# VectorE's order in pairs, and two of POOL's groups rounded and split, in a DLRM tower with a compressed interaction network

**Profiler page.** One profiled execution on the slowest core, in us unless ns is written; L12 is line 12 of the kernel. 1 busy time (PEld: TensorE's weight loads), 2 busy tenths in 40 slices (PEclk: granted clock), 3 DMA queues, 4 the chain that ended last, 5 costly groups with the idle time before them and its releaser, 6 DMA issues.

```text
span 627.2 us, 7360 instructions
## 1 busy us (share of the span) xinstructions
PE 611.2 (97%) x2042; PEld 383.4 (61%) x2042; DVE 553.0 (88%) x505; ACT 345.0 (55%) x445; POOL 516.0 (82%) x324
## 2 busy tenths in 40 slices
PE   4899999999999999999999999999999999999998
PEld 1555665666666666666666666666766666666553
DVE  1578999999999999999999999999999999999652
ACT  3345656474656556474655547474555647465323
POOL 6687989989898989989898988989898998749160
PEclk9999999999999999999999999999999999999999
DMA  9788553719164462818254471917345381902000
GB/s 223 221 287 300 176 183 126 255 37 339 34 240 142 151 204 71 308 28 305 77 198 158 127 253 44 336 29 263 119 157 199 95 285 28 324 27 69 0 0 0
DMA packets 75244, 100.63 MB, mean 160 GB/s; under 512 B 15809, under 2 KB 30657, under 8 KB 75234
## 3 DMA queue, kind: packets, MB, share of 16 engines
q1 hardware_dynamic: 65536, 94.57, 43.5%
q10 hardware_dynamic: 4578, 4.66, 2.6%
q0 software_dynamic: 5120, 1.29, 1.8%
HBM read 94.10 MB, written 6.39 MB: 160 GB/s over the span
## 4 chain that ended last, share of the span: by engine, by line
PE 89%; DMA 3%; POOL 3%; issue 1%; ACT 1%; DVE 1%; SPq 0%; DVEq 0%; ACTq 0%
PE acc L735 40%; PE acc L744 31%; PE acc L749 16%; POOL gathered L346 3%; DMA x_scratch<-gathered 1%; PE split L819 1%; DMA gathered<-tables,rows_now 1%; DMA x_pairs<-x_scratch 1%; PE split L756 1%; DVE split L608 1%; ACT xk_sb L464 0%; DVE prod_lo L617 0%; DMA ids_sb<-ids 0%; ACT prod_hi L459 0%; PE xk_ps L824 0%
## 5 line engine op out<-in xcount | busy, mean ns | idle before, releaser
L355 POOL TENSOR_TENSOR plain<-x_pairs,xk_sb 128x1024 f32<-128x1024 f32 x144 | 341.4, 2397 | 44.6 <-ACT xk_sb L464 43.6
L459 ACT CAST prod_hi<-split 128x1024 fp32r<-128x1024 f32 x219 | 220.2, 1014 | 191.6 <-DVE split L608 191.0
L735 PE MATMUL acc<-plain,w_plain 128*128 128x512 f32 x608 | 284.3, 592 | 0.0
L608 DVE TENSOR_TENSOR split<-x_pairs,xk_ps 128x1024 f32<-128x1024 f32 x219 | 267.2, 1227 | 15.7 <-DMA x_pairs<-x_scratch 0.8
L617 DVE TENSOR_TENSOR prod_lo<-split,prod_hi 128x1024 fp32r<-128x1024 f32 x219 | 266.2, 1219 | 10.0 <-ACT prod_hi L459 10.0
L744 PE MATMUL acc<-prod_hi,w_lo 128*128 128x512 f32 x438 | 230.0, 525 | 1.7 <-ACT prod_hi L459 1.7
L346 POOL DMA_INDIRECT gathered<-tables,rows_now x160 | 153.9, 962 | 39.3 <-issue 34.4
L744 PE MATMUL acc<-prod_hi,w_hi 128*128 128x512 f32 x438 | 172.1, 393 | 0.0
L735 PEld LDWEIGHTS acc<-plain,w_plain 128*128 128x128 f32 x608 | 114.7, 189 | 89.5 <-issue 77.0
L749 PE MATMUL acc<-prod_lo,w_hi 128*128 128x512 f32 x438 | 136.7, 393 | 0.0
L744 PEld LDWEIGHTS acc<-prod_hi,w_lo 128*128 128x128 f32 x438 | 82.5, 188 | 49.5 <-issue 36.6
(11 more groups left out here) (41 smaller groups left out, 91.2 us busy)
## 6 DMA issues: line engine op xcount, KB each, us to landing
x_pairs<-x_scratch SPq DMA_DIRECT2D x78, 1024.0 KB, 7.1
x_scratch<-gathered SPq DMA_DIRECT2D x16, 360.0 KB, 2.7
gathered<-tables,rows_now POOLq DMA_INDIRECT x160, 5.9
x_other<-x_scratch SPq DMA_DIRECT2D x32, 80.0 KB
x_pairs<-x_scratch SPq DMA_DIRECT2D x4, 512.0 KB, 5.7
x_other<-x_scratch SPq DMA_DIRECT2D x16, 96.0 KB
wt_sb<-wt ACTq DMA_DIRECT2D x2, 512.0 KB, 4.2
x_scratch<-gathered SPq DMA_DIRECT2D x16, 30.0 KB, 2.5
```

What stands on the lines that cost most here:

```text
L355: nc.gpsimd.tensor_tensor(plain[:, plain_buffer(g), 0:k, :], x0_pairs[:, parity, c:c + k, :], over_chunks(xk[:, parity, :], k), ALU.mult). ...
L459: nc.scalar.copy(prod_hi[:, buf, 0:k, :], split[:, psum_buffer(g), 0:k, :]).then_inc(hi_ready, 1)
L608: nc.vector.tensor_tensor(split[:, psum_buffer(g), 0:k, :], x0_pairs[:, parity, c:c + k, :], over_chunks(xk_ps[parity][:, :], k), ALU.mult ...
L735: last = nc.tensor.matmul(out, w_plain[layer][:, g, j, :], plain[:, slot, j, :], start=start, stop=(n == len(groups) - 1 and j == k - 1))
```

**Starting point.**

- median of three runs: 630.49 us
- the profiled execution's own time: 630.33 us
- its span in the profile: 627.2 us
- TensorE (PE) busy: 611.2 us, 97%
- VectorE (DVE) busy: 553.0 us, 88%
- POOL busy: 516.0 us, 82%
- ScalarE (ACT) busy: 345.0 us, 55%
- ScalarE's roundings waiting for VectorE's products: 191.0 us over 142 waits
- VectorE's subtractions waiting for a rounding: 10.0 us over 30 waits
- POOL's products waiting for `xk_sb`: 43.6 us over 15 waits

**Task.**

```python
for idx, (W, b) in enumerate(params):          # 3 layers of 128
    z = jnp.einsum('bhd,bkd,hks->bsd', x0, xk, W) + b[None, :, None]
    z = jax.nn.relu(z)
    if idx != n_layers - 1:
        xk = z[:, :64, :]
        direct.append(z[:, 64:, :])
    else:
        direct.append(z)
logit = jnp.sum(jnp.concatenate(direct, axis=1), axis=-1)
...
h = jnp.concatenate([logit, dense_ctx], axis=1)
y = relu(relu(h @ W_top1 + b_top1) @ W_top2 + b_top2) @ W_top3
```

**Modification.** Layer 1's chunks 12 and 13 and layer 0's chunk 6 become kind "y": POOL still multiplies them into its own buffers, ScalarE rounds them from there, VectorE subtracts, and TensorE does them as split groups. Layer 0 of the first tile, which had chunk 6 plain, keeps it so (kind "q"). VectorE's multiplications and subtractions, which alternated, are put in pairs. The first tile's gathers come later in POOL's order, and the store of the result uses a part of another buffer.

```diff
-GROUPS = [[("s", 0, 2), ("s", 2, 2), ("p", 6, 1), ("s", 4, 2)],
+GROUPS = [[("s", 0, 2), ("s", 2, 2), ("y", 6, 1), ("s", 4, 2)],
           [("s", 0, 2), ("p", 2, 2), ("s", 4, 2), ("p", 6, 2), ("s", 8, 2), ("s", 10, 2),
-           ("p", 12, 2), ("s", 14, 2), ("p", 18, 2), ("s", 16, 2)],
+           ("y", 12, 2), ("s", 14, 2), ("p", 18, 2), ("s", 16, 2)],
...
-FIRST_GATHERS_AFTER = [(4, 5), (5, 6), (6, 6), (6, 6), (6, GJ)] + [(GJ, GJ)] * (P_TILE - 5)
+FIRST_GATHERS_AFTER = [(4, 4), (4, 4), (4, 4), (4, 6), (6, GJ)] + [(GJ, GJ)] * (P_TILE - 5)
...
-            def round_group(layer, i, s, g, parity):
+            def round_group(layer, i, s, m, p, parity, last=False):
...
+                g = split_number(layer, i, last)
                 buf = split_buffer(g, parity)
+                if (layer, i) in Y:
+                    product = plain[:, plain_buffer(of_pool(layer, i)), 0:k, :]
+                    act.wait_ge(plain_ready, p + (of_pool(layer, i) + 1))
+                else:
+                    product = split[:, psum_buffer(layer, i, last), 0:k, :]
+                    act.wait_ge(split_ready, m + (product_number(layer, i, last) + 1))
                 if not (isinstance(s, int) and s + g < SPLIT_RING):
                     act.wait_ge(split_used, s + (g + 1 - SPLIT_RING))
-                nc.scalar.copy(prod_hi[:, buf, 0:k, :], split[:, psum_buffer(g), 0:k, :]).then_inc(hi_ready, 1)
+                nc.scalar.copy(prod_hi[:, buf, 0:k, :], product).then_inc(hi_ready, 1)
...
-            def multiply(layer, i, s, g, parity):
+            def multiply(layer, i, s, parity, first=False, last=False):
...
+                m = product_number(layer, i, last) - PSUM_RING
+                behind = (multiplied_last if last else multiplied)[m] if m >= 0 else multiplied[m] - S_TILE
+                if not first or m >= W[1]:
+                    dve.wait_ge(lo_ready, s + (behind + 1))
...
-                for i in range(S[1]):
...
-                    multiply(1, i, s, i, parity)
-                    if i > (W[1] if first else 0):
-                        rest(1, i - 1, s, i - 1, parity)
-                    elif not first:
-                        rest(2, S[2] - 1, s, -1, parity)
...
+                    multiply1(0)
+                    rest(2, S[2] - 1, s, -1, parity)
+                    rest(1, 0, s, 0, parity)
+                    multiply1(1)
+                    multiply1(2)
+                    rest(1, 1, s, 1, parity)
+                    rest(1, 2, s, 2, parity)
+                    multiply1(3)
+                multiply1(5)
+                rest(1, 3, s, 3, parity)
+                rest(1, 4, s, 4, parity)
+                rest(1, 5, s, 5, parity)
+                multiply1(6)
...
-                    multiply(0, 0, s, g, 1 - parity)
-                    rest(1, S[1] - 1, s, g - 1, parity)
-                    for i in range(1, S[0]):
...
-                        multiply(0, i, s, g + i, 1 - parity)
-                        rest(0, i - 1, s, g + i - 1, parity)
-                    rest(0, S[0] - 1, s, g + S[0] - 1, parity)
+                    multiply0(0)
+                    rest(1, 6, s, 6, parity)
+                    rest(0, 0, s, g, parity)
+                    multiply0(1)
+                    multiply0(3)
+                    rest(0, 1, s, g + 1, parity)
+                    rest(0, 2, s, g + 2, parity)
+                    rest(0, 3, s, g + 3, parity)
...
-                for i in range(S[2]):
-                    multiply(2, i, s, g + i, parity)
-                    if i:
-                        rest(2, i - 1, s, g + i - 1, parity)
-                    if i == 2:
-                        sum_over_d(0, direct01, t, acc_read[1], t + 1, direct01_free)
+                multiply(2, 0, s, parity, last=last)
+                multiply(2, 1, s, parity, last=last)
+                rest(2, 0, s, g, parity, last)
+                rest(2, 1, s, g + 1, parity, last)
+                multiply(2, 2, s, parity, last=last)
+                multiply(2, 3, s, parity, last=last)
+                rest(2, 2, s, g + 2, parity, last)
+                sum_over_d(0, direct01, t, acc_read[1], t + 1, direct01_free)
+                rest(2, 3, s, g + 3, parity, last)
+                multiply(2, 4, s, parity, last=last)
...
                         for j in range(k):
                             for w in (w_lo, w_hi):
-                                nc.tensor.matmul(out, w[layer][:, g, j, :], prod_hi[:, buf, j, :],
-                                                 start=start, stop=False)
+                                if kind == "y" and j == k - 1 and w is w_hi:
+                                    pe.wait_ge(lo_ready, s + (s_before + g + 1))
+                                last = nc.tensor.matmul(out, w[layer][:, g, j, :], prod_hi[:, buf, j, :],
+                                                        start=start, stop=False)
                                 start = False
-                        pe.wait_ge(lo_ready, s + (s_before + g + 1))
+                        if kind == "y":
+
+                            pooled += 1
+                            last.then_inc(plain_used, 1)
+                        else:
+                            pe.wait_ge(lo_ready, s + (s_before + g + 1))
```

More of the change, by code:

```diff
@@ L67, with of_kind @@
 WIDE = 2
-FIRST_GROUPS = [[("d", 0, 2), ("d", 2, 2), ("d", 4, 2), ("p", 6, 1)],
+FIRST_GROUPS = [[("d", 0, 2), ("d", 2, 2), ("d", 4, 2), ("q", 6, 1)],
                 [("d", 0, 2), ("d", 4, 2), ("p", 2, 2), ("s", 8, 2), ("p", 6, 2), ("s", 10, 2),
-                 ("p", 12, 2), ("s", 14, 2), ("p", 18, 2), ("s", 16, 2)]]
+                 ("y", 12, 2), ("s", 14, 2), ("p", 18, 2), ("s", 16, 2)]]
 WHOLE = [[(c, k) for what, c, k in groups if what == "d"] for groups in FIRST_GROUPS]
[L76 to L81, removed]
+def of_kind(kinds, layer):
+    return [(c, k) for what, c, k in GROUPS[layer] if what in kinds]
+S = [len(of_kind("sy", layer)) for layer in range(3)]
+PL = [len(of_kind("py", layer)) for layer in range(3)]
+M = [len(of_kind("s", layer)) for layer in range(3)]
+Y = {(layer, of_kind("sy", layer).index(group)): of_kind("py", layer).index(group)
+     for layer in range(3) for group in of_kind("y", layer)}
 S_TILE, P_TILE = sum(S), sum(PL)
 W = [len(groups) for groups in WHOLE]
-assert W[0] == S[0] and WHOLE[0] == of_kind("s", 0) and WHOLE[1] == of_kind("s", 1)[:W[1]]
-assert all([(c, k) for what, c, k in FIRST_GROUPS[layer] if what == kind] == of_kind(kind, layer)[skipped:]
-           for layer in range(2) for kind, skipped in (("s", W[layer]), ("p", 0)))
+assert WHOLE[0] == of_kind("s", 0) and WHOLE[1] == of_kind("sy", 1)[:W[1]]
+assert all([(c, k) for what, c, k in FIRST_GROUPS[1] if what in kinds] == of_kind(kinds, 1)[skipped:]
+           for kinds, skipped in (("sy", W[1]), ("py", 0)))
 S_START = -W[1]
@@ L91 @@
 PLAIN_RING = 5
-assert P_TILE % PLAIN_RING == 0
+assert P_TILE % PLAIN_RING == 0 and 2 * S_TILE % SPLIT_RING == 0
+assert S == [4, 7, 5] and list(Y) == [(0, 2), (1, 4)] and sum(M) % PSUM_RING == 0 and W[1] % PSUM_RING == 0
 EARLY_QUADS = 2
 EARLY_USED = 3
-assert all(c >= EARLY_QUADS * QUAD for c, _ in of_kind("s", 2)[EARLY_USED:])
+assert all(c >= EARLY_QUADS * QUAD for c, _ in of_kind("s", 2)[EARLY_USED:]) and not of_kind("y", 2)
 assert all(c >= EARLY_QUADS * QUAD for _, c, _ in GROUPS[2][GROUPS[2].index(("s", *of_kind("s", 2)[EARLY_USED - 1])):])
@@ L148, in build @@
         w0m_sb = staging[:, CHUNKS0 + 2 * CHUNKS:2 * CHUNKS0 + 2 * CHUNKS, :]
-        w_plain = [sb(f"w{i}_plain", [P, PL[i], WIDE, LAYER]) for i in range(3)]
+        w_plain = [None] + [sb(f"w{i}_plain", [P, len(of_kind("p", i)), WIDE, LAYER]) for i in (1, 2)]
         w_hi = [sb(f"w{i}_hi", [P, S[i], WIDE, LAYER], F32R) for i in range(3)]
@@ L167, in build @@
         bt2_sb = sb("bt2_sb", [P, H2 // P])
-        y_sb = sb("y_sb", [1, BATCH])
+        y_sb = direct01[0:1, :]
         acc = [ctx.enter_context(nc.psum_tensor(f"acc{i}", [P, N], F32)) for i in range(2)]
@@ L239, in split_buffer, with split_number, product_number, psum_buffer @@
             return (S_START + g + parity * S_TILE) % SPLIT_RING
-        def psum_buffer(g):
-            return (S_START + g) % PSUM_RING
+        def split_number(layer, i, last=False):
+            return i + {1: 0, 0: S[1], 2: S[1] + (0 if last else S[0])}[layer]
+        def product_number(layer, i, last=False):
+            done = sum((layer, j) not in Y for j in range(i))
+            return done + {1: 0, 0: M[1], 2: M[1] + (0 if last else M[0])}[layer]
+        def psum_buffer(layer, i, last=False):
+            return product_number(layer, i, last) % PSUM_RING
+        def of_pool(layer, i):
+            return Y[layer, i] + (0 if layer == 1 else PL[1])
         def plain_buffer(g):
@@ L351, in multiply @@
             def multiply(layer, i, g, parity):
-                c, k = of_kind("p", layer)[i]
+                c, k = of_kind("py", layer)[i]
```

(106 more changed lines are left out.)

14 lines of the change are left out of this document (7 added, 7 removed).

**Estimate beforehand.** TensorE was taken to bound a middle tile at 35.7 us. ScalarE's late rounding gave +9 us in all, a second loop through POOL +18 us; the likeliest time lay between, 643 us, range 634 to 650.

**Outcome.** Change in run time: +7.7%.

| | before | after |
|---|---|---|
| median | 630.12 us (4 runs) | 679.83 us (4 runs: 677.35 to 680.63) |
| ratio | 1 | 1.0775, 95% interval 1.0749 to 1.0802 |
| the profiled execution's own time | 630.33 us | 680.63 us |
| its span | 627.2 us | 678.5 us |
| TensorE's granted clock, mean | 1.00 | 0.982 |

What follows compares the result with a forecast made beforehand.

Steps and rivals of the forecast that it cites:

- TensorE gains 0.5 us a turn: TensorE, middle tile: one group and a half turned from plain to split take 0.5 us off its 35.7 us.
- The fourth rounding of layer 0 delays the evacuation of layer 1 by 1.0 us, and TensorE waits about 1.1 us: ScalarE: this rounding waits for TensorE's last group of layer 1 and stands ahead of the evacuation; net +0.6 us a tile.
- A second loop through POOL takes 37.0 us: POOL's product of chunks 12 and 13, roundings, eight VectorE steps, evacuation: 37.0 us against 35.7, +18 us over 14 tiles.
- The likeliest case lies between the two: Whole kernel: a time between the late rounding's +9 us and the POOL loop's +18 us, 643 us.
- With that pace VectorE still fits into 35.2 us: VectorE, each tile: one and a half more subtractions, two in a row starting 1.16 us apart, still fit 35.2 us.

**Why the prediction was wrong.**

The forecast was slower, 643 us, range 634 to 650. The kernel took 679.83 us against 630.12, so the side was right and the loss was nearly four times the forecast one: 49.7 us instead of 13.

**The main cause.** A turn of the loop grew from 35.7 to 39.1 us, and the loop that sets it goes through POOL. VectorE's subtraction for chunks 12 and 13 has both operands in SBUF, and it does not run while POOL multiplies. It started at 282.10 us, POOL's product ended at 283.72, and the subtraction ended 1.1 us later, after 2.71 us instead of 1.22. With that operand taken from PSUM and nothing else changed, the kernel took 658.34 us, 21.5 less, and an ordinary turn 37.6. Some 19 of the 21.5 us are this wait; the others lie in the kernel's start, ahead of the first such subtraction. Behind that loop stands a second bound, VectorE's own list with the waits in it, which became longer than TensorE's work: with two more edits, the second of which filled one of these waits, the kernel took 646.84 us. The 16.7 us that remain against 630.12 are not explained by a run.

**"TensorE gains 0.5 us a turn."** Never collected: TensorE no longer bounded, and waited 1.78 us in each turn. With the paired order alone, and POOL's groups plain, the kernel took 630.62 us, so that the loss comes entirely with the two groups; with the groups alone and the old order it took 680.08 us.

**"The fourth rounding of layer 0 delays the evacuation of layer 1 by 1.0 us, and TensorE waits about 1.1 us."** The place was right and the size too small. The evacuation starts 2.2 to 3.8 us after layer 1 is done (331.1 to 333.29 in one turn, 290.3 to 294.17 in another), since that rounding waits for late products too, and TensorE waits 1.78 us for layer 2's first rounding in each turn. Part of that delay comes from what went before in the turn: with the operand from PSUM, layer 2 evacuated later and one multiplication moved ahead of a subtraction, TensorE waited 1.19 us.

**"A second loop through POOL takes 37.0 us."** This is the loop that binds, but its entry was mis-sized. The sum took POOL's third product of layer 1 (22.4 us behind the layer's input) and a rounding (1.0), and had the subtraction start there. The trace shows that it is released by the fourth: from POOL's start at 257.80 to the fourth product's end at 283.72 are 25.9 us, one product and one gather more. To the end of the subtraction are 1.1 us, seven more steps of VectorE end at 292.86 (8.0), the last roundings let the evacuation start at 294.17 (1.3), and POOL starts again at 296.94 (2.8). The sum is 39.1. What failed is the supposition that a subtraction costs the same wherever its operands lie: in the turns of the kernel before, every subtraction had one in PSUM, so none of those rows could show this price. It was carried over from them all the same. In some turns TensorE's fallen clock made VectorE come just as late by another path, so that the subtraction began as POOL's product ended and took 1.2 to 1.5 us. These turns were as long as the others, and with layer 2 evacuated later, where the subtraction was held up whether the clock fell or not, they were as long again (39.1 us).

**"The likeliest case lies between the two."** Of two loops the longer one sets the pace, and the forecast's own loop through POOL gave 18 us more, 648 us, and not 643. This cost 5 us of the miss, and the range held 648 as well.

The Trainium skill says in "SBUF — State Buffer", section "Who interferes with whom", that a VectorE instruction with two SBUF inputs contends with a GpSimd instruction that reads SBUF, and the second to issue is blocked until the first finishes. The trace agrees: wherever such a subtraction began while POOL was well within a product, it ended 1.1 us behind it, after 2.71 us in this kernel, 3.47 us where the two started together, and 2.55 us with layer 2 evacuated later. With a PSUM operand it took 1.22 us in the middle of a product. And in the changed kernel's last turns, where POOL was idle, it took 1.22 us with both operands in SBUF:

```profile
596.30 1.22 DVE L648 TENSOR_TENSOR prod_lo<-plain,prod_hi 128x1024 fp32r<-128x1024 f32 x1
```

**"With that pace VectorE still fits into 35.2 us."** Wrong by the waits inside its list, and by 0.3 us in the steps. With the SBUF operand out of the way a turn took 37.6 us, of which VectorE waited 1.82 and 0.26 and worked the rest, 35.5. The wait of 1.8 us came with the paired order, also where only the order was changed: the fourth rounding of layer 2 stands in ScalarE's list behind the evacuation of layer 0, which takes about 2.6 us, and VectorE comes to its subtraction with nothing put between. With a multiplication put ahead of it, and layer 2 evacuated later, the time fell from 658.34 to 646.84 us. The old order together with the PSUM operand was not tried. Evacuating layer 2 later did not shorten the kernel by itself, neither in the changed kernel (677.75 us) nor with the PSUM operand (659.87).

**What stays open.** Of the 49.7 us, 21.5 went with the operand from PSUM and 11.5 more with the two other edits together (layer 2 evacuated later, and the last multiplication of layer 2 moved ahead of the fourth subtraction). The last 16.7 (646.84 against 630.12) go with a turn of 36.9 us, in which VectorE works 35.8 and waits 1.1, and TensorE waits 1.2 for layer 2's first rounding. Which of these holds the turn is not shown. Whether layer 0's fourth rounding, put behind the evacuation, would give some of it back was not tried. All three runs with the PSUM operand compute wrong remainders, so none of them is a kernel to use.

**What TensorE's lower clock adds.** TensorE was granted 0.50 of its clock for about three microseconds in six of the 14 turns of the changed kernel. Inside the turns it added next to nothing, as the loop through POOL was as long anyway (39.12 us with it in one turn, 39.14 without in the one before). With the operand from PSUM it came to light: two such turns took 38.78 and 39.20 us instead of 37.6. With layer 2 evacuated later as well, it was hidden again (37.87 and 37.74 against 37.74). It fell in the changed kernel's start too (0.91 from 20 to 40 us), and there some 2 us of the 21.5 lie; whether the clock is their cause is not shown.

**What to carry to other kernels.**

Before moving work to another engine or buffer, look where its operands will lie. If every such VectorE instruction in the profile has an operand in PSUM, the profile holds no price for both in SBUF. Beside POOL's products that price was the rest of the product in progress, up to 3.47 − 1.22 = 2.25 us here. In a pipeline of several in-order engines, add up each engine's list with the waits inside it, not its busy time alone, follow every loop with all entry points, and let the longest one set the forecast. A reordering that leaves a wait of 1.8 us in an engine's list is free only while another engine bounds (630.62 us with the paired order alone), and the next change may spend that slack.

**What the runs showed of the hardware.**

A VectorE subtraction of 128x1024 numbers took 1.22 us with one operand in PSUM, POOL busy or not. With both in SBUF it took 1.22 us while POOL was idle, and up to 3.47 us beside POOL's multiplication, ending 1.1 us behind it. The profile shows no idle time for this, only a longer instruction. It goes the other way too: POOL's gather that was due while such a subtraction ran took 1.78 us instead of 0.97, and 0.97 again with the subtraction's operand in PSUM. ScalarE's rounding from SBUF beside POOL's product was not held up (1.05 us against 1.01 from PSUM).

TensorE's granted clock was 1.00 in every turn before. After, it fell in places, for instance here (busy time by stretch of the changed kernel: length, then PE, PEld, DVE, ACT, POOL, PEclk, DMA share, GB/s):

```profile
297.00:300.00 3.00, 1.20 (x5) 0.68 (x5) 2.98 (x4) 2.52 (x3) 3.00 (x2) 0.99 0.02 1
300.00:303.20 3.20, 3.20 (x5) 1.83 (x6) 3.20 (x3) 0.88 (x1) 3.20 (x2) 0.50 0.00 0
303.20:339.00 35.80, 34.02 (x121) 22.27 (x119) 32.12 (x31) 21.42 (x28) 29.71 (x20) 1.00 0.50 167
```

That is 1.2 instead of 2.4 GHz for some three microseconds. Shortly before, TensorE had stood idle for 1.02 us at 291.9 and for 1.79 us up to 298.74. Other turns had the same idle times and kept the full clock: 1.11 us up to 97.38 and 1.79 up to 103.22, and the clock stayed at 1.00.
